# Slot attention: coefficient copies to ScalarE, the scale folded into factors, prefix sums moved by a step, and six products moved from Pool to VectorE

### What does this kernel compute?

```python
def step(carry, xs):                       # over time t
    Sk, Sv = carry
    q_t, k_t, v_t, w_t, g_t, b_t = xs
    gt = jnp.exp(g_t)                      # decay of each of 128 slots
    bw = b_t[:, :, None] * w_t             # writing weights
    Sk = Sk * gt[:, :, None, :] + k_t[..., :, None] * bw[:, :, None, :]
    Sv = Sv * gt[..., None] + bw[..., None] * v_t[:, :, None, :]
    s = jnp.einsum('bhd,bhdm->bhm', q_t, Sk) * SCALE
    a = jax.nn.softmax(s, axis=-1)
    o_t = jnp.einsum('bhm,bhmd->bhd', a, Sv)
    return ((Sk, Sv), o_t)
```

### Which lines change?

The three copies of coefficients to other partitions (c_far) go from VectorE to ScalarE, at the end of step 2's exponentials. SCALE is folded into the masks and into ScalarE's copies, so that the maximum is already scaled and the separate bias is gone. The prefix sums of the next head move one step forward (the first one from step 0 of a head to step 3 of the head before, the second from step 1 to step 0), and Pool's exponents, Newton steps and base with them (step 1 to 0, step 2 to 1). The six products of left factors and w go from Pool to VectorE: five at the end of step 2, the base in step 3 ahead of the maximum; the function pool_products, with the same six, is gone.

```diff
@@ constants
-    base = np.repeat(mask[:, BASE][:, None], B, axis=1)
+    base = np.repeat(mask[:, BASE][:, None], B, axis=1) * np.float32(SCALE)
+    half = half * np.float32(SCALE)
@@ pe_XR
-            pe.wait_ge(S["pool_X"], eh + 1)
+            pe.wait_ge(S["dve_X"], eh + 1)
@@ ScalarE
+        def act_cfar(act, h, hp):
+
+            act.wait_ge(S["pool_c"], h + 1)
+            nc.scalar.activation(c_far[0:HALF, hp], c[0:HALF, hp], ACT.Copy)
+            nc.scalar.activation(c_far[HALF:HALF + QTR, hp], c[0:QTR, hp], ACT.Copy)
+            nc.scalar.activation(c_far[HALF + QTR:P, hp], c[HALF:HALF + QTR, hp], ACT.Copy).then_inc(S["act_cfar"], 1)
+
...
-            nc.scalar.activation(AL[0:HALF, L64], A[0:HALF, :, HALF:P], ACT.Copy)
+            nc.scalar.activation(AL[0:HALF, L64], A[0:HALF, :, HALF:P], ACT.Copy, scale=SCALE)
...
-            act.wait_ge(S["dve_bias"], s + 1)
+            act.wait_ge(S["dve_max"], s + 1)
...
-                last = nc.scalar.activation(a[:, b, :], UR[:, 0, b, :], ACT.Exp, bias=bias[:, b:b + 1], scale=SCALE,
+                last = nc.scalar.activation(a[:, b, :], UR[:, 0, b, :], ACT.Exp, bias=negmax[:, b:b + 1],
...
-                nc.scalar.activation(Sk[:].rearrange("p b d -> p (b d)"), B7[:, 0], ACT.Copy).then_inc(S["act_Sk"], 1)
+                nc.scalar.activation(Sk[:].rearrange("p b d -> p (b d)"), B7[:, 0], ACT.Copy, scale=SCALE).then_inc(S["act_Sk"], 1)
...
+            if n == 2 and not last_head:
+                act_cfar(act, h + 1, 1 - hp)
@@ VectorE
-        def dve_far(dve, h, hp):
-
-            dve.wait_ge(S["pool_c"], h + 1)
-            nc.vector.tensor_copy(c_far[0:HALF, hp], c[0:HALF, hp])
-            nc.vector.tensor_copy(c_far[HALF:HALF + QTR, hp], c[0:QTR, hp])
-            nc.vector.tensor_copy(c_far[HALF + QTR:P, hp], c[HALF:HALF + QTR, hp]).then_inc(S["dve_far"], 1)
-
+        def dve_products(dve, fh, fp, base):
+
+            wt = flat(wT[:, fp])
+            if base:
+                dve.wait_ge(S["act_F"], NFS * fh + 6)
+                nc.vector.tensor_tensor(flat(F[:, fp, BASE_X]), flat(F[:, fp, BASE_X]), wt, ALU.mult).then_inc(S["dve_X"], 1)
+                return
+            dve.wait_ge(S["dve_silu"], NP * fh + 1)
+            dve.wait_ge(S["act_F"], NFS * fh + 4)
+            for slot, size in ((F8, 8), (F16, 16)):
+                dst = flat(F[:, fp, slot])
+                nc.vector.tensor_tensor(lefts(dst, size), lefts(dst, size), lefts(wt, size), ALU.mult)
+            for size in (HALF, QTR):
+                nc.vector.tensor_tensor(far_view(fp, size), far_view(fp, size), far_blocks(wt, size, 0), ALU.mult)
+            nc.vector.tensor_tensor(flat(F[:, fp, TAIL]), flat(F[:, fp, TAIL]), wt, ALU.mult)
...
+            if n == NC - 1 and not last_head:
+                dve_products(dve, h + 1, 1 - hp, True)
             dve.wait_ge(S["pe_R"], s + 1)
             nc.vector.tensor_reduce(negmax[:], UR[:, 0], X, ALU.max, negate=True).then_inc(S["dve_max"], 1)
-            dve.wait_ge(S["dve_max"], s + 1)
-            nc.vector.tensor_scalar(bias[:], negmax[:], SCALE, None, ALU.mult).then_inc(S["dve_bias"], 1)
...
-            if n < 2 and not last_head:
-                dve_sums(dve, h + 1, n)
+            if n == 0 and not last_head:
+                dve_sums(dve, h + 1, 1)
             if n == 2 and not last_head:
-                dve_far(dve, h + 1, 1 - hp)
-
+                dve_products(dve, h + 1, 1 - hp, False)
+            if n == NC - 1 and two_on(h):
+                dve_sums(dve, h + 2, 0)
@@ Pool
-            if n == 1 and not last_head:
+            if n == 0 and not last_head:
                 pool_exponents(pool, h + 1, 1 - hp)
                 pool_newton(pool, h + 1, 1 - hp)
-            if n == 2 and not last_head:
+            if n == 1 and not last_head:
                 pool_base(pool, h + 1, 1 - hp)
-                pool_products(pool, h + 1, 1 - hp)
@@ VectorE, before the loop
                 if piece == (0, 0, 1):
                     dve_sumsq(dve, 0)
-            dve_far(dve, 0, 0)
+                    dve_products(dve, 0, 0, False)
+            dve_products(dve, 0, 0, True)
             dve.wait_ge(S["zeros_set"], 3)
             dve_A(dve, 0)
+            dve_sums(dve, 1, 0)
@@ ScalarE, before the loop
+            act_cfar(act, 0, 0)
@@ Pool, before the loop
-            pool_products(pool, 0, 0)
```

More of the change, by code:

```diff
@@ L339, in slot_attention @@
         negmax = ph.sb("negmax", [P, B])
-        bias = ph.sb("bias", [P, B])
         a = ph.sb("a", [P, B, D])
@@ L362, in slot_attention @@
             "act_kv act_a act_AL act_far act_XR act_Sk act_Xend act_O act_piece act_tap act_tanh act_sq act_F "
-            "dve_prod dve_KV dve_max dve_bias dve_A dve_PM dve_aF dve_conv dve_silu dve_ss dve_g1 dve_far "
+            "dve_prod dve_KV dve_max dve_A dve_PM dve_aF dve_conv dve_silu dve_ss dve_g1 act_cfar "
             "dve_low dve_sum128 dve_sum8 "
-            "pool_c pool_n pool_l pool_mid pool_E pool_X").split()}
+            "pool_c pool_n pool_l pool_mid pool_E dve_X").split()}
         w_in = [ph.sem(f"w_in{n}") for n in range(2)]
@@ L561, in act_rows @@
             last.then_inc(S["act_kv"], 1)
+        def act_cfar(act, h, hp):
[3 more added lines that the diff above has]
+            nc.scalar.activation(c_far[HALF + QTR:P, hp], c[HALF:HALF + QTR, hp], ACT.Copy).then_inc(S["act_cfar"], 1)
         def act_XR(act, eh, en, ep, es):
-            act.wait_ge(S["dve_far"], eh + 1)
+            act.wait_ge(S["act_cfar"], eh + 1)
             after(act, S["pe_S"], es)
@@ L578, in act_AL @@
             A = UR[:, 1]
-            nc.scalar.activation(AL[0:HALF, L64], A[0:HALF, :, HALF:P], ACT.Copy)
-            nc.scalar.activation(AL[HALF:HALF + QTR, L32, :, 0:QTR], A[0:QTR, :, QTR:HALF], ACT.Copy)
-            nc.scalar.activation(AL[HALF + QTR:P, L32, :, QTR:HALF], A[HALF:HALF + QTR, :, HALF + QTR:P], ACT.Copy)\
+            nc.scalar.activation(AL[0:HALF, L64], A[0:HALF, :, HALF:P], ACT.Copy, scale=SCALE)
+            nc.scalar.activation(AL[HALF:HALF + QTR, L32, :, 0:QTR], A[0:QTR, :, QTR:HALF], ACT.Copy, scale=SCALE)
+            nc.scalar.activation(AL[HALF + QTR:P, L32, :, QTR:HALF], A[HALF:HALF + QTR, :, HALF + QTR:P], ACT.Copy, scale=SCALE)\
                 .then_inc(S["act_AL"], 1)
@@ L790, in dve_step, with two_on @@
                 dve_conv(dve, *conv, (3,))
-            if n < 2 and not last_head:
-                dve_sums(dve, h + 1, n)
+            if n == 0 and not last_head:
+                dve_sums(dve, h + 1, 1)
             if n == 2 and not last_head:
-                dve_far(dve, h + 1, 1 - hp)
+                dve_products(dve, h + 1, 1 - hp, False)
+            if n == NC - 1 and two_on(h):
+                dve_sums(dve, h + 2, 0)
+        def two_on(h):
+            return not (isinstance(h, int) and h + 2 >= H)
         def pool_taps(pool, h, hp):
@@ L865, in pool_base @@
                                     mid8[:].unsqueeze(2).broadcast_to([P, BT // SUB, SUB]), ALU.subtract).then_inc(S["pool_E"], 1)
[L867 to L881, removed]
         def pool_step(pool, h, n, hp, nxt, prev, silu, conv, piece, last_head):
-            taps_too = not (isinstance(h, int) and h + 2 >= H)
-            if n == 0 and taps_too:
+            if n == 0 and two_on(h):
                 pool_taps(pool, h + 2, hp)
-            if n == 1 and not last_head:
+            if n == 0 and not last_head:
                 pool_exponents(pool, h + 1, 1 - hp)
                 pool_newton(pool, h + 1, 1 - hp)
-            if n == 2 and not last_head:
+            if n == 1 and not last_head:
                 pool_base(pool, h + 1, 1 - hp)
-                pool_products(pool, h + 1, 1 - hp)
             if n == NC - 1:
```

### What does the profiler show before the change?

How to read it: one execution, slowest core, us unless ns; L and a number is a source line. 1 busy time by engine, 2 the same in 40 slices (tenths; PEclk the granted TensorE clock), 3 DMA queues, 4 the chain that set the end, 5 groups by cost and what they waited for, 6 DMA issues and landing times. The chain is left out here.

```text
span 1980.6 us, 27011 instructions
## 1 busy us (share of the span) xinstructions
PE 1623.0 (82%) x8688; PEld 1210.7 (61%) x8688; DVE 1247.5 (63%) x2654; ACT 903.2 (46%) x2136; POOL 603.1 (30%) x725
## 2 busy tenths in 40 slices
PE   5447879887888788878887877797999877879998
PEld 2225667666776677667766774575666535756665
DVE  4266888888888888888888842344444313654442
ACT  3545666566656665666556633541222222222221
POOL 0072475447644764476447600220000000000000
PEclk9678999999999999999999888898999887979999
DMA  1600010100010000000100003710000010000000
GB/s 56 227 22 1 19 30 20 30 22 28 19 30 22 27 20 29 22 27 20 30 23 25 12 8 109 198 64 0 0 0 0 1 38 1 1 1 0 0 0 22
DMA packets 63897, 59.62 MB, mean 30 GB/s; under 512 B 12513, under 2 KB 58146, under 8 KB 62498
## 3 DMA queue, kind: packets, MB, share of 16 engines
q1 hardware_dynamic: 63778, 58.34, 9.8%
HBM read 40.50 MB, written 17.83 MB: 29 GB/s over the span
## 5 line engine op out<-in xcount | busy, mean ns | idle before, releaser
L664 DVE SCALAR_TENSOR_TENSOR gsa_raw<-gsa_pieceT,gsa_taps,gsa_raw 128x1022 f32<-128x1022 f32 (+2 forms) x192 | 290.3, 1512 | 14.4 <-ACT gsa_raw L538 14.0
L390 PE MATMUL gsa_V<-hT,gsa_weights 128*128 128x512 f32 x512 | 244.9, 623 | 62.1 <-DMA gsa_weights<-in_L_attn_a_Ww 27.0
L1321 PE MATMUL ffn_ps_up<-w_up,ffn_hc 128*128 128x512 f32 x512 | 236.3, 606 | 0.0
L493 PE MATMUL gsa_UR<-const,gsa_PT 128*128 128x128 f32 x736 | 112.2, 311 | 126.7 <-DVE gsa_PT L751 126.7
L390 PEld LDWEIGHTS gsa_V<-hT,gsa_weights 128*128 128x128 f32 x512 | 96.7, 199 | 172.0 <-issue 137.8
L493 PEld LDWEIGHTS gsa_UR<-const,gsa_PT 128*128 128x128 f32 x736 | 96.4, 161 | 135.2 <-DVE gsa_PT L751 135.2
L1387 ACT ACTIVATE ffn_tg<-ffn_ps_up 128x512 f32<-128x512 f32 x64 | 38.2, 598 | 298.0 <-PE ffn_ps_up L1321 298.0
L840 POOL TENSOR_TENSOR gsa_F<-gsa_sum 128x512 f32<-128x512 f32 x32 | 51.7, 1614 | 385.1 <-DVE gsa_sum L717 385.1
L1321 PEld LDWEIGHTS ffn_ps_up<-w_up,ffn_hc 128*128 128x128 f32 x512 | 94.1, 194 | 100.1 <-issue 100.1
L628 ACT ACTIVATE gsa_a<-gsa_UR,gsa_bias 128x128 f32<-128x128 f32 x128 | 45.9, 363 | 239.0 <-DVE gsa_bias L770 239.0
L1464 DVE SCALAR_TENSOR_TENSOR ffn_sg<-ffn_tg,ffn_ps_up 128x512 f32<-128x512 f32 x64 | 44.0, 687 | 143.1 <-ACT ffn_tg L1387 143.1
(11 more groups left out here) (266 smaller groups left out, 3995.0 us busy)
## 6 DMA issues: line engine op xcount, KB each, us to landing
n_scratch<-decay_n SPq DMA_DIRECT2D x16, 512.0 KB, 4.9
gsa_sum<-n_scratch SPq DMA_DIRECT2D x16, 512.0 KB, 3.8
o_scratch<-gsa_o SPq DMA_DIRECT2D x64, 128.0 KB, 2.0
gate_o<-o_scratch SPq DMA_DIRECT2D x8, 1024.0 KB, 5.3
gsa_weights<-in_L_attn_a_Wq SPq DMA_DIRECT2D x16, 128.0 KB, 2.4
gsa_weights<-in_L_attn_a_Wk SPq DMA_DIRECT2D x16, 128.0 KB, 2.4
gsa_weights<-in_L_attn_a_Wv SPq DMA_DIRECT2D x16, 128.0 KB, 2.5
gsa_weights<-in_L_attn_a_Ww SPq DMA_DIRECT2D x16, 128.0 KB, 2.8
```

Of the source, the lines that this page charges most:

```text
L390: last = nc.tensor.matmul(V[:, x], weights[:, hp, names.index(order[p]), k, :], hT[:, k, x * T:(x + 1) * T], start=k == 0, stop=k == KC - 1)
L493: last = nc.tensor.matmul(UR[:, 0, b, :], PT[:, x, b, :], ident, is_transpose=True, start=x == 0, stop=x == parts - 1)
L664: nc.vector.scalar_tensor_tensor(raw[:, p % 2, :, back:T], pieceT[:, p % 2, :, 0:T - back], taps[:, hp, j, KW - 1 - back:KW - back], raw[: ...
L1321: last = nc.tensor.matmul(ps_up[:, q % 2, c * EQ // 2:(c + 1) * EQ // 2, :], hc[:, par, k], W["up"][:, k, q * EQ + c * EQ // 2:q * EQ + (c ...
```

### How fast was the old version?

| | us |
|---|---|
| median of 3 runs | 1982.9 (1981.39 to 1983.15) |
| the profiled execution's own time | 1982.47 |
| its span | 1980.6 |
| busy in the span: PE, DVE, ACT, POOL | 1623.0, 1247.5, 903.2, 603.1 |
| busy in 300 to 1100 (800 us): PE, DVE, ACT, POOL | 675.33, 687.32, 500.93, 433.63 |
| PE waiting for DVE's PT (L493 for L751), 500 to 950 | 62.7, 21 times |
| ACT waiting for DVE's bias (L628 for L770), 500 to 950 | 109.2, 28 times |
| first PT product of step 2 of one head, and of the next | starts at 660.97 and 726.66 |

### Did it help?

Change in run time: +0.74%.

The changed kernel takes 1994.9 us (median of five runs, 1987.2 to 2002.9), against 1981.4 us before (five runs, 1976.6 to 1983.2): a ratio of 1.0074, 95% interval 1.0041 to 1.0106. It is slower, by 13.5 us (0.7%), and its runs lie further apart.

What follows compares the result with a forecast made beforehand. VectorE was taken to bound the 16-head slot attention loop; per head 4.9 - 4.7 - 0.7 - 1.0 - 1.1 = -2.6 us, times 16 = -42 us, giving 1941 us, range 1908 to 1972.

Steps and rivals of the forecast that it cites:

- only move: Per head: the two prefix sums go to an earlier step, with no time added or saved for them.
- the remaining relief of the taps and SiLU passes: Convolution and SiLU passes freed of Pool: relief beyond the third tap's -1.0 us, set as cancelled by the seed's delays.
- the side of relief: Third tap of the convolution, 2.29 us beside Pool's products and 1.28 without: -1.0 us per head; SiLU's remaining relief cancelled.
- The rival that was named: Seed's four operations held 1.2 to 2.3 us beside Pool, products too: +4 us per head, 2045 us; any slowdown 0.09.
- The price of the products: Six products added to VectorE, two full and four half-width: about +4.9 us per head.
- The base product in the gap ahead of the maximum: Step 3: base product fills VectorE's 1.07 us wait for TensorE, -1.1 us per head.
- The row of the bias: Four scalings of the bias leave VectorE, 0.17 us each: -0.7 us per head; ScalarE's exponentials start that much earlier.
- the forecast sum: All terms together: -2.6 us per head, times 16 heads = -42 us.
- 4.7 us a head for the three copies: Three copies of eight coefficients, held 1.23, 1.21 and 2.29 us beside Pool's products, leave VectorE: -4.7 us per head.

### Why was the prediction wrong?

**The main cause.** The forward order (prefix sums and Pool's exponents a step earlier) made Pool form the next head's exponents in step 0, beside the end of VectorE's step, where nothing hides a delay. Two of the four small operations of the Newton steps' start (the seed) took 1.01 and 0.96 us instead of 0.17, the k pass of SiLU 2.01 instead of 1.22, the third tap 2.91 instead of 1.27: 4.1 us in the head read, 3.9 on average over 13 heads. Holding Pool's exponents back until VectorE's second prefix sum, one wait and nothing else, brought all four to their short lengths, step 0 from 19.8 to 16.0 us (means), and the kernel from 1994.9 to 1935.2 us; with the whole order put back it took 1929.0. The kernel before took 1981.4. So the parts of the change other than the order are worth about -52 us together, and the order about +66. Before, Pool's exponents ran in step 1, where the second tap caught most of the delay (2.21 us for 1.28), and that tap stands beside ScalarE's chain from the maximum to PM (masked scores that VectorE goes on with), for which VectorE waits anyway:

```profile
715.22 2.21 DVE L664 SCALAR_TENSOR_TENSOR gsa_raw<-gsa_pieceT,gsa_taps,gsa_raw 128x1020 f32<-128x1020 f32 x1
```

The third tap that took 2.91 us started 1.83 us ahead of the end of Pool's operation and was 1.64 us late. Pool loses in the same way: its operation that began 1.1 us ahead of the end of the k pass took 2.87 us, against 1.89 where VectorE left it alone. ScalarE does not: with the copies of the same eight coefficients on it, beside Pool's products, each took 0.19 to 0.21 us:

```profile
684.01 0.19 ACT L566 ACTIVATE gsa_c_far<-gsa_c 64x8 f32<-64x8 f32 x1
```

The Trainium skill, "SBUF — State Buffer", section "Who interferes with whom", says that a VectorE instruction with two inputs in SBUF contends with a GpSimd instruction that reads SBUF, that copies and scalar operations on SBUF can contend too, that the one that comes second waits for the whole of the other, and that ScalarE never waits. The traces agree with it in these rows; the two held operations of the seed are such scalar operations.

**The step that failed.** The forecast was 1941 us. It said that the sums "only move", and it let the delays that the seed's operations catch beside Pool cancel the remaining relief of the taps and SiLU passes: the whole move of the order was set to zero. Against the old order the forward one measured 4.6 us a head (66.63 less 62.03). Two things were wrong in that term. The k pass of SiLU and the third tap, which it had only on the side of relief, were themselves held in step 0. And the relief came where it shortens little: in the changed kernel step 1's second tap took 1.27 us instead of 2.20, but VectorE's longest wait for PM behind it grew from 0.83 to 1.58 us (means of 13 heads), while a delay at the end of step 0 is paid in full.

**The rival that was named.** The strongest case that the prediction made against itself was that the seed's four operations, moved beside Pool, are each held 1.2 to 2.3 us as the copies had been, and the products too: +4 us a head and 2045 us, or 2000 us if half of it came. (Half of +4 us, 16 times, gives about 2013, so the 2000 does not follow from its own figure.) That 1995 was measured comes near it partly by luck. Of its list only two of the seed's operations were held, 1.6 us together; the products, in steps where Pool is idle, were not held at all (1.28 us for a pair of the narrow ones, 1.21 for the base). The other 2.4 us were caught by the SiLU pass and the third tap, which it did not name.

**What held.** The price of the products, 4.9 us forecast and 5.0 measured in one head. The base product in the gap ahead of the maximum: VectorE had waited 1.07 us for TensorE there, and in the changed kernel the maximum follows the product without a wait in the head read, after 0.3 us on average. The row of the bias was read too low: it took 0.17 us in three steps but 0.56 in step 1, 1.1 us a head instead of 0.7. With the order put back, copies, scale and products together gave -52 us, where the forecast sum said -42.

**What held only in company.** The forecast took VectorE for the bound throughout, and 4.7 us a head for the three copies, held beside Pool's products, as a saving by themselves. With the copies on ScalarE and the scale folded, and nothing else changed, the kernel took 1985.2 us, no faster than before. Pool's products then end the step: TensorE waited 6.33 us for the last of them, and the taps beside it took 3.1 and 3.0 us. The copies' time is had only once Pool's products are off that chain, on VectorE or earlier:

| us | old order | forward order |
|---|---|---|
| products on Pool, copies on ScalarE, scale folded | 1985.2 | 1953.1 |
| products on VectorE, copies on ScalarE, scale folded | 1929.0 | 1994.9 |

Either cure is a gain, 56 us by moving the products and 32 us by the forward order, and both together a loss. The products' load on VectorE is also seen: in the forward order their move costs 42 us, by 1.3 us in step 2 and 1.7 in step 3, more than the spare time there can take.

**What stays open.** With Pool held back, the early sums leave step 3 longer by 2.3 us and step 1 shorter by 1.5 than in the old order. The first sum, 3.0 us in two instructions, now stands at the end of step 3, straight ahead of the next head's PT; its second instruction, and the PT behind it:

```profile
604.43 2.29 DVE L719 TENSOR_TENSOR_SCAN gsa_sum<-gsa_keep,gsa_sum 128x1024 f32<-128x1024 bf16 x1
606.64 0.86 DVE L767 TENSOR_TENSOR gsa_PT<-gsa_UL,gsa_F 128x128 f32<-128x128 f32 x4
```

Whether the 6 us between these two kernels come from the place of the sums or from TensorE's lower clock (below) is open: with Pool held back, five of 14 heads had the lower clock in step 0 and took 17.4 to 17.6 us there, and most of the others 15.3, against 16.2 in the old order. The exact share of the lower clock in the 13.5 us was not separated by a run either. But the delay of step 0 is not the clock's: at a granted clock of 1.00 throughout, one step 0 took 16.26 us before, 19.54 changed and 15.30 with Pool held back.

### What carries over to other kernels?

A wait on an engine off the critical path can be worth more than its work: before you move work to fill an idle engine earlier, look at which instructions of the busy engine will then run beside it, and whether a gap after them hides a delay. An instruction that is long because it waits is not a saving until you know what it waited beside; take it away alone and look at what then ends the step. When a helper engine's order in the program is edited, look in its trace whether its start moved: its semaphores may place it, not its step.

### What was not expected of the hardware?

TensorE's granted clock falls to the lower level in the middle of the loop, in the two heads shown here while TensorE stood idle, and where that falls decides what it costs. The stretches of one head before (us, then PE, PEld, DVE, ACT and POOL busy, PEclk, DMA share, GB/s):

```profile
676.00:680.00 4.00, 0.00 (x0) 0.00 (x0) 3.97 (x3) 1.87 (x4) 4.00 (x4) 0.79 0.47 163
680.00:684.00 4.00, 2.39 (x11) 2.39 (x12) 3.37 (x7) 0.00 (x0) 2.33 (x2) 0.50 0.00 1
684.00:688.00 4.00, 4.00 (x31) 3.76 (x30) 2.63 (x6) 2.82 (x11) 0.46 (x2) 0.86 0.01 2
```

TensorE had been idle while VectorE copied; the clock fell to 0.50 (1.2 of 2.4 GHz) and rose again within the step. The changed kernel has no one place for it. In one head it fell in step 0, while TensorE waited 2.81 us for PT, and stayed down with TensorE busy for most of the stretch:

```profile
834.67 2.40 PE L493 MATMUL gsa_UR<-const,gsa_PT 128*128 128x128 f32 x10 [2.81 <-DVE gsa_PT L769]
```

```profile
834.00:838.00 4.00, 3.33 (x16) 3.34 (x17) 3.30 (x7) 0.36 (x3) 0.00 (x0) 0.50 0.00 0
838.00:842.00 4.00, 4.00 (x21) 4.00 (x20) 1.53 (x4) 2.59 (x11) 0.00 (x0) 0.50 0.00 0
842.00:846.00 4.00, 4.00 (x19) 4.00 (x20) 0.00 (x0) 0.28 (x2) 0.32 (x1) 0.50 0.00 0
846.00:850.00 4.00, 4.00 (x11) 1.95 (x10) 3.39 (x11) 1.75 (x4) 4.00 (x5) 0.80 0.00 0
```

A wait of 2.88 us at the same place in another head left the clock at 1.00 through the whole step (701.47 to 721.01), so the wait alone does not decide it. The step 0 with the fall took 24.7 us where its neighbours took 19.6; another took 21.6. These two make 7 of the 13.3 us by which the 14 heads grew, in this one profile, and may be why the changed kernel's runs spread over 15.7 us where those before spread over 6.5; a run that shows it apart was not made.
